# In the first image GpSimd begins its large splits behind VectorE's normalising of the same step

**Profile.** One profiled execution on the slowest core, in us unless ns is written; L12 is line 12 of the kernel. 1 busy time (PEld: TensorE's weight loads), 2 busy tenths in 40 slices (PEclk: granted clock), 3 DMA queues, 4 the chain that ended last, 5 costly groups with the idle time before them and its releaser, 6 DMA issues.

```text
span 167.1 us, 2601 instructions
## 1 busy us (share of the span) xinstructions
PE 161.3 (97%) x965; PEld 135.0 (81%) x965; DVE 128.6 (77%) x217; ACT 93.8 (56%) x178; POOL 68.2 (41%) x79
## 2 busy tenths in 40 slices
PE   7998999899999999999999999999999999999994
PEld 6875787687888887888788887888788888888893
DVE  1334797999888877788888887588889888888612
ACT  3034477678557546537566655447576666665710
POOL 1016685287102295262425287251525252830420
DMA  4602221000000010000000110000000101000111
GB/s 138 208 0 53 77 64 62 0 4 2 2 0 0 4 63 0 0 0 4 0 0 22 43 65 1 0 0 0 0 6 2 63 3 64 0 0 0 63 67 63
DMA packets 2829, 4.76 MB, mean 29 GB/s; under 512 B 448, under 2 KB 1280, under 8 KB 2816
## 3 DMA queue, kind: packets, MB, share of 16 engines
q1 hardware_dynamic: 2304, 4.39, 7.6%
q10 hardware_dynamic: 512, 0.20, 0.6%
HBM read 2.49 MB, written 2.10 MB: 27 GB/s over the span
## 4 chain that ended last, share of the span: by engine, by line
PE 87%; DVE 9%; ACT 2%; issue 1%; POOL 0%; ACTq 0%; DVEq 0%; POOLq 0%
PE numer L347 23%; PE turned L327 15%; PE ring L231 9%; PE ring L233 8%; PE ring L232 8%; PE aux L293 4%; DVE negmax L720 3%; PE aux L354 3%; PE aux L243 2%; PE aux L237 2%; DVE P L728 2%; PE aux L360 2%; PE ring L237 2%; PE aux L231 2%; PE aux L233 2%; PE aux L232 2%
## 5 line engine op out<-in xcount | busy, mean ns | idle before, releaser
L877 POOL TENSOR_SCALAR shift<-negmax,rho 128x1 f32<-128x1 f32 x32 | 26.8, 838 | 72.0 <-DVE negmax L720 69.9
L720 DVE TENSOR_REDUCE negmax<-ring 128x1 f32<-128x1024 f32 x32 | 39.1, 1223 | 14.5 <-PE ring L233 14.0
L552 ACT ACTIVATE PT_hi<-turned 128x512 fp32r<-128x512 f32 x62 | 33.6, 596 | 14.9 <-PE turned L327 14.8
L544 ACT ACTIVATE P<-ring,shift 128x1024 f32<-128x1024 f32 x32 | 35.8, 1118 | 10.9 <-POOL shift L877 10.7
L735 DVE TENSOR_TENSOR PT_lo<-turned,PT_hi 128x512 fp32r<-128x512 f32 x62 | 39.6, 680 | 0.6 <-ACT PT_hi L552 0.4
L327 PE MATMUL turned<-identity,P 128*128 128x128 f32 x256 | 33.4, 273 | 0.0
L327 PEld LDWEIGHTS turned<-identity,P 128*128 128x128 f32 x256 | 29.6, 141 | 3.1
L231 PE MATMUL ring<-Z_hi,t_hi 128*128 128x512 f32 x64 | 26.7, 417 | 0.4 <-ACT P L544 0.3
L728 DVE TENSOR_SCALAR P<-P,rden 128x1024 f32<-128x1024 f32 x32 | 25.4, 792 | 1.1
L233 PE MATMUL ring<-Z_lo,t_hi 128*128 128x512 f32 x64 | 25.2, 394 | 0.0
L232 PE MATMUL ring<-Z_hi,t_lo 128*128 128x512 f32 x64 | 25.2, 393 | 0.0
(11 more groups left out here) (119 smaller groups left out, 202.4 us busy)
## 6 DMA issues: line engine op xcount, KB each, us to landing
out_dram<-result SPq DMA_DIRECT2D x7, 256.0 KB, 2.0
X<-x_dram SPq DMA_DIRECT2D x3, 512.0 KB, 4.3
X<-x_dram SPq DMA_DIRECT2D x2, 256.0 KB, 3.9
out_dram<-result SPq DMA_DIRECT2D x1, 192.0 KB, 1.9
w<-weights_dram SPq DMA_DIRECT2D x1, 128.0 KB, 5.2
wi<-inner_dram ACTq DMA_DIRECT2D x1, 64.2 KB, 5.4
pg_w<-pg_weights_dram ACTq DMA_DIRECT2D x1, 64.0 KB, 3.4
pg_b<-pg_bias_dram ACTq DMA_DIRECT2D x1, 64.0 KB, 5.0
```

The costliest lines, as they stand in the source:

```text
L544: nc.scalar.activation(P[:, n % P_BUFFERS, :], ring[:, n % 2, :], ACT.Exp, bias=shift[:, t:t + 1], accum_out=den[:, t:t + 1]).then_inc(pro ...
L552: nc.scalar.activation(PT_hi[:, group % GROUPS, half_chunks(half), k * TILE:(k + 1) * TILE], turned[:, columns(half)].rearrange("p (j r) - ...
L720: nc.vector.tensor_reduce(negmax[:, t:t + 1], ring[:, n % 2, :], AX.X, ALU.max, negate=True).then_inc(max_ready, 1)
L877: nc.gpsimd.tensor_scalar(shift[:, t:t + 1], negmax[:, t:t + 1], rho[:, b % 2, t:t + 1], rho[:, b % 2, t:t + 1], ALU.subtract, ALU.add).th ...
```

**Timings so far.**

| | before |
|---|---|
| median of 3 runs | 169.17 us (169.02 to 169.28) |
| span of the profiled execution, first to last instruction | 167.1 us |
| TensorE matmuls busy | 161.3 us (97% of the span) |
| VectorE busy | 128.6 us (77%) |
| ScalarE busy | 93.8 us (56%) |
| GpSimd busy | 68.2 us (41%) |
| TensorE's granted clock | 1.000 |

**Task.**

```python
# layer 0, per image (x_flat: 128 x 1024, N = 1024)
g_x, theta_x = conv1x1(x_flat, g_w, g_b).T, conv1x1(x_flat, theta_w, theta_b).T
phi_x = conv1x1(x_flat, phi_w, phi_b)
y = (theta_x @ phi_x / N) @ g_x
x = x_flat + conv1x1(y.T, out_w, out_b)
# layer 1, per image
theta, phi = conv1x1(x, theta_w, theta_b), conv1x1(x, phi_w, phi_b)
scores = einsum('cp,cq->pq', theta, phi) / sqrt(128)
attn = softmax(scores, axis=-1)
f = einsum('pq,cq->cp', attn, x)
out = x + conv1x1(f, conv1_w, conv1_b)
```

**Patch.** One wait is added to GpSimd's loop. In the first image (i == 0, steps n = 0 to 7) it waits, behind `row_shift(n + 2)` and before anything else of the step, until VectorE has ended `norm(n + 1)`. Only steps 0 to 3 have splits of the first image behind that wait; no instruction's work or shape changes.

```diff
@@ -912,6 +912,8 @@
                     row_shift(n + 2)
                 if t == 0 and i >= 1:
                     finish((i - 1) * GROUPS)
+                if i == 0:
+                    pool.wait_ge(probs_normed, n + 2)
                 if i + 1 < IMAGES:
                     if t == 0 and i:
                         high_x(i + 1)
```

**Predicted.** The prediction took TensorE as nearly always busy, with the chain of waits through it and VectorE, the tighter in the first image. A gain of 0.7 less 0.15 us made 0.55, giving 168.6 us, range 168.1 to 169.3.

**Outcome.** The kernel needs nearly the same time, 0.25% less.

| | before | after |
|---|---|---|
| median of 20 runs each | 169.03 us (168.75 to 169.33) | 168.57 us (168.24 to 169.01) |
| ratio after / before | | 0.9975, 95% interval 0.9968 to 0.9981 |
| profiled execution: its span (and own time) | 167.1 us | 166.8 us (168.62 us) |

What follows compares the result with a forecast made beforehand.

Steps and rivals of the forecast that it cites:

- The normalising at 29 us: VectorE's third normalising, at 28.88 us: about 0.75 us instead of 1.58, of which TensorE can use about 0.7.
- The sum: Whole kernel: 0.7 us gained at TensorE less 0.15 us given back, making 0.55 us.
- the give-back: At the normalising at 36.82 us: GpSimd's later third value split makes Z's split cover more of it, costing 0.1 to 0.2 us.
- a gap closed ahead of 44 us stays closed: TensorE from 44 us on: busy for 120.59 of 123 us, so a gap closed earlier stays closed.
- The later waits: GpSimd's waits later in the kernel: already met when reached.
- The way to the other side: Z's split wholly covers the normalising at 36.82 us (1.58 us), TensorE loses another 0.5: about 169.6 us; slower's chance 0.08.

**Why the prediction was right, and one of its reasons wrong.**

The main cause: in the first image GpSimd's subtraction that makes the low part of the second value split ran beside VectorE's third normalising and stretched it from 0.75 to 1.58 us, on the path to AT_lo, for which TensorE sat idle for 0.74 us. (The normalising scales a row of probabilities. AT_lo is the low part of a matrix of the next image's set-up, needed for the product that gives its Z; t_lo is the low part of an operand of the scores, PT_lo that of the transposed row, and negmax the row maxima. Normalisings are counted from the start of the first image; the third is that of step 1, the fifth that of step 3.) With the change that normalising took 0.75 us, and the kernel 168.57 us instead of 169.03. With the wait in step 1 alone the kernel took 168.52 us and this normalising 0.76 us. With the waits everywhere but there it took 169.08 us and the normalising 1.57 us, against 168.94 us for the kernel before on that chip. The two medians stand 0.56 us apart, of which 0.42 is gain over the kernel before.

Point by point:

- The normalising at 29 us was forecast to fall from 1.58 to 0.75 us, with about 0.7 us of use to TensorE. It fell to 0.75, and the product that waits for AT_lo began 0.68 us earlier, counted from VectorE's t_lo of step 1. The prediction cut 0.83 to 0.7 because TensorE had been idle for only 0.74 us; what cut it was another limit. Before, negmax began 0.07 us ahead of PT_lo's end. After, PT_lo ends at 31.02 us and negmax begins at 31.08, when the scores that it reads have just been made: TensorE's scores had become the limit. The chain that ended last in the trace after shows it (start us, us, what):

```profile
30.82 0.24 PE ring L233
31.06 0.02 issue
31.08 1.22 DVE negmax L720
```

- The sum held nothing for the fourth normalising, and rightly. With its overlap removed and the third's kept, it fell from 1.00 to 0.75 us and the kernel took 169.08 us, which is no gain.
- 0.1 to 0.2 us was to be given back at the fifth normalising. It grew from 0.90 to 1.14 us, so 0.24 was given back. The size came out near the forecast by luck, for its reason did not act.
- The reason for the give-back was wrong. The prediction put it on the third value split, which starts later behind its shift and would push the split of Z behind it. It did start 0.72 us behind its shift instead of at once (0.09 us later, counted from t_lo), but GpSimd still had 0.24 us of idle time before the cast of Z. Without any wait in that step the fifth normalising took the same 1.14 us, and with that wait kept and step 1's left out it kept its 0.90. What came late was Z itself, from ScalarE.
- That a gap closed ahead of 44 us stays closed held: 0.44 us were left at the next image's first value product, and 0.42 at VectorE's last instruction.
- The later waits were said to be met when reached, and were: in the trace after, GpSimd waits for a normalising only twice, 1.33 us in step 1 and 0.72 us in step 2.
- The sum, 0.55 us, was 0.09 above the measured 0.46. The larger give-back (0.24 and not 0.15) accounts for that. That the time itself, 168.6 us, was met within 0.03 us is luck as well: the sum was taken from 169.17 us, the median of the kernel's first three executions, and all twenty have a median of 169.03.
- The way to the other side, a fifth normalising of 1.58 us and 169.6 us, did not come: Z's subtraction reached only 0.58 us into it. The further 0.5 us that it charged rested on no row.

ScalarE's timeline shows why Z did not come 0.68 us earlier. Before:

```profile
31.93 1.09 ACT L552 ACTIVATE PT_hi<-turned 128x512 fp32r<-128x512 f32 x2 [0.22 <-PE turned L327]
33.35 1.12 ACT L544 ACTIVATE P<-ring,shift 128x1024 f32<-128x1024 f32 x1 [0.33 <-POOL shift L877]
...
34.46 0.68 ACT L519 ACTIVATE Z<-aux,d 128x512 f32<-128x512 f32 x1
```

And after:

```profile
32.14 1.08 ACT L552 ACTIVATE PT_hi<-turned 128x512 fp32r<-128x512 f32 x2 [0.22 <-PE turned L327]
33.11 1.13 ACT L544 ACTIVATE P<-ring,shift 128x1024 f32<-128x1024 f32 x1
...
34.20 0.70 ACT L519 ACTIVATE Z<-aux,d 128x512 f32<-128x512 f32 x1
```

Before, the exponentials (L544) waited 0.33 us for the shift, which waits for the row maximum that the long normalising held up. After, they start with no wait, right behind ScalarE's PT_hi, and those two come as soon as TensorE's transposes, which the change does not touch. Counted from the t_lo, PT_hi starts at 3.91 us before and 3.92 after, and Z at 6.44 before and 5.98 after: only 0.46 us earlier. The fifth normalising comes 0.68 us earlier, so it meets 0.23 us more of GpSimd's subtraction of Z (0.58 us of it instead of 0.35). With half of the value subtraction left beside the third normalising, Z came 0.41 us earlier and the fifth normalising 0.41 as well; it kept its 0.90 us, and the kernel took 168.51 us.

That this second overlap costs time is shown too: with the subtraction of Z's first half made for a quarter of its columns, which leaves out a part of the computation, it no longer reached the fifth normalising, which then took 0.76 us. The next value product came 0.22 us earlier, and the kernel took 168.29 us, against 168.52 us with the wait in step 1 alone.

**What to carry to other kernels.**

A mean hides a collision such as this one: the normalising line showed 792 ns over 32 instructions, and one of them had 1,579. Ask for the minimum, median and maximum of a line, and look up what GpSimd ran beside the longest, and whether an idle gap of the bottleneck engine hangs on it. When one collision is taken away, follow the two engines to their next meeting: they need not move by the same amount. Here they moved by 0.68 and 0.46 us, and the next collision grew by the difference, 0.22 us (0.24 measured).

**What the runs showed of the hardware.**

GpSimd's instruction holds the normalising (128x1024 float32, one SBUF input, written to SBUF) fully, and does not merely slow it. Each time that GpSimd held it, the normalising ended 0.54 to 0.56 us behind the end of the GpSimd instruction beside it: 29.91 and 30.46 us and again 37.17 and 37.72 before, 36.92 and 37.48 after, 32.94 and 33.49 with the wait in step 1 alone, 29.40 and 29.94 with half of the subtraction. So what counts is where the GpSimd instruction ends, not how long it is. In these five, GpSimd ran on for 1.03, 0.35, 0.58, 0.45 and 0.63 us behind the normalising's start, and the normalising took 0.83, 0.15, 0.39, 0.25 and 0.42 us more than its 0.75: each time about 0.2 us less than the overlap. This is in line with the Trainium skill, page "SBUF — State Buffer", section "Who interferes with whom", by which VectorE and GpSimd share a pair of ports as an exclusive lock held for a whole instruction, and one of them fully blocks. The same section says that a VectorE instruction with at most one SBUF input outside the 2-port modes does not contend with GpSimd; PT_lo (one input in PSUM, one in SBUF) and negmax beside the subtraction kept their 1.28 and 1.22 us, as it says. The normalising has one SBUF input as well and does contend; in which mode it ran, no run here shows.

The hold works the other way too. GpSimd's subtraction of the third value part (128x256) took 1.07 us where it began inside the normalising (with the wait in step 1 alone), and 0.74 us clear of it (with the whole change). In the trace after, the tiny shift (128x1) took 0.36 us alone, at 32.41 us, and 0.92 us from 39.98 us, beside a normalising that had begun at 39.91.

The start times do not tell who holds whom. Before, the normalising begins at 28.88 us and the subtraction at 28.90, and it is the normalising that is held: the subtraction takes 1.01 us there, as it does away from any normalising. Eight microseconds earlier it is the other way round: the shift begins at 20.83 us and the normalising at 20.85, and it is the shift that is held (0.87 us), while the normalising takes 0.78. The same page of the Trainium skill says that whoever issues first gets the ports; the starts in this profile are too close together to show who that was.
